# Layer 3 attention: output bias moved from TensorE matmuls to a GpSimd addition, and ScalarE's squares put behind its key copies

**Profile.** The page is one execution under the profiler, slowest core; times in us unless marked ns, Lnnn a source line. Parts: engine busy times, 40 slices in busy tenths (PEclk is TensorE's granted clock), DMA queues, the critical chain, the costliest instruction groups (busy, mean ns, idle before and its releaser), DMA issues.

```text
span 1571.9 us, 26699 instructions
## 1 busy us (share of the span) xinstructions
PE 1314.4 (84%) x7871; PEld 1045.0 (66%) x7872; DVE 872.1 (55%) x2484; ACT 709.2 (45%) x1693; POOL 393.8 (25%) x569
## 2 busy tenths in 40 slices
PE   7999967629989999999995999876409994899688
PEld 6999855317768998898985666555305663666455
DVE  3888856600016777777777266667502333787543
ACT  4666632314435666666662233343103331787331
POOL 1111223740004333333302000022260003775200
PEclk9999955559998999999995599987559996899689
DMA  8200010223320000000004000000022111000001
GB/s 195 100 0 0 1 41 24 84 91 96 113 61 21 15 12 12 13 10 13 13 1 167 1 10 7 3 1 24 7 69 78 40 42 27 18 17 8 0 15 40
DMA packets 56474, 58.55 MB, mean 37 GB/s; under 512 B 12658, under 2 KB 46371, under 8 KB 55267
## 3 DMA queue, kind: packets, MB, share of 16 engines
q1 hardware_dynamic: 50269, 45.20, 9.5%
q0 software_dynamic: 6144, 12.60, 2.8%
HBM read 35.91 MB, written 21.86 MB: 37 GB/s over the span
## 4 chain that ended last, share of the span: by engine, by line
PE 47%; issue 14%; DVE 7%; ACT 5%; POOL 3%; DVEq 1%; DMA 1%; POOLq 1%; ACTq 0%; SPq 0%
PE banks L378 9%; PE banks L1532 5%; PE banks L486 5%; PE banks L501 4%; PE banks L1989 4%; PE banks L1540 3%; POOL slots_x L1711 3%; PE banks L527 2%; PE banks L513 2%; PE banks L2007 2%; DVE sb_X L2120 2%; ACT sb_raw L1174 2%; PE banks L1389 1%; PE banks L1999 1%; PE banks L1506 1%
## 5 line engine op out<-in xcount | busy, mean ns | idle before, releaser
L378 PE MATMUL banks<-sb_ctxT,sb_fold 96*128 (+1 forms) x1536 | 251.3, 299 | 9.6 <-POOLq L288 9.0
L378 PEld LDWEIGHTS banks<-sb_ctxT,sb_fold 96*128 96x128 f32 x1536 | 218.0, 194 | 10.7 <-POOLq L288 9.2
L486 PE MATMUL banks<-sb_work 128*128 128x128 f32 x960 | 136.0, 278 | 2.0 <-issue 1.8
L320 POOL TENSOR_TENSOR sb_ve<-sb_mv,sb_epss 128x1 f32<-128x1 f32 (+1 forms) x104 | 20.7, 199 | 466.1 <-DVE sb_mv L315 466.1
L582 ACT COPY sb_work<-banks 128x256 f32<-128x256 f32 (+1 forms) x160 | 78.2, 489 | 106.2 <-PE banks L513 103.5
L486 PEld LDWEIGHTS banks<-sb_work 128*128 128x128 f32 x960 | 119.9, 191 | 4.8 <-issue 2.1
L1540 PEld LDWEIGHTS banks<-sb_w,sb_hid 128*128 128x128 f32 x704 | 88.4, 191 | 42.2 <-issue 25.9
L1711 POOL DMA_INDIRECT slots_x<-sb_xall,sb_raw x96 | 92.5, 964 | 83.5 <-DVE sb_raw L1786 29.4
L1532 PE MATMUL banks<-sb_xall,sb_w 128*128 (+1 forms) x224 | 110.9, 614 | 2.1 <-DVE sb_X L2093 1.2
L2120 DVE SCALAR_TENSOR_TENSOR sb_X<-banks,sb_gates,sb_X 128x128 f32 (+1 forms) x256 | 82.4, 349 | 45.3 <-PE banks L1540 29.0
L679 DVE TENSOR_REDUCE sb_top<-banks 128x6 f32<-128x462 f32 (+1 forms) x160 | 85.8, 536 | 38.5 <-PE banks L501 37.2
(11 more groups left out here) (254 smaller groups left out, 2741.2 us busy)
## 6 DMA issues: line engine op xcount, KB each, us to landing
slots_x<-sb_w SPq DMA_DIRECT2D x4, 1024.0 KB, 14.7
sb_w<-in_L_w SPq DMA_DIRECT2D x16, 256.0 KB, 3.0
sb_score<-slots_x SPq DMA_DIRECT2D x16, 256.0 KB, 2.8
slots_y<-sb_silu SPq DMA_DIRECT2D x16, 256.0 KB, 2.3
sb_raw<-in_L_w SPq DMA_DIRECT2D x1, 4096.0 KB, 14.3
sb_score<-slots_x SPq DMA_DIRECT2D x39, 64.0 KB, 1.8
slots_y<-sb_silu SPq DMA_DIRECT2D x39, 64.0 KB, 1.5
sb_fold<-in_L_w SPq DMA_DIRECT2D x1, 2048.0 KB, 19.0
```

The costliest lines, as they stand in the source:

```text
L378: ins = pe.matmul(dst[:, 2 * i * S2:2 * (i + 1) * S2], fold_w[:, (h + i) * P:(h + i + 1) * P], ctxT[:, ds(first_seq * S2, 2 * S2)], start= ...
L486: ins = pe.matmul(bank[7][:, 0:D], probsT[:, i * P:(i + 1) * P], vals[:, i * P:(i + 1) * P], start=(i == 0), stop=(i == a.wide // P - 1))
```

**Timings so far.**

| what | value |
|---|---|
| time, median of 3 runs | 1573.63 us (1571.15 to 1575.65) |
| time of the profiled execution, and its span | 1573.63 us, 1571.9 us |
| steady steps, 1352 to 1432 us: TensorE busy in 16 us | 14.87 to 15.11 us, granted clock 1.00 |
| the same, VectorE / ScalarE / GpSimd | 12.51 to 12.76 / 12.85 to 13.00 / 12.29 to 12.30 us |
| 1464 to 1480 us (the stage drains): TensorE busy | 11.66 us, granted clock 0.61 |
| bias matmuls (L1117) in the stage | 64 records, 16.1 us busy |

**Reference program.**

```python
def _L3_xattn_ref(x, latents, mask, ...):      # 2 heads of 64
    xn = layernorm(x, ln_x_g, ln_x_b)
    ln = layernorm(latents, ln_l_g, ln_l_b)
    q = ln @ Wq.T
    kv = jnp.concatenate([xn @ Wkv.T, ln @ Wlkv.T], axis=1)
    k, v = (kv[..., :INNER], kv[..., INNER:])
    q, k, v = (split_heads(q), split_heads(k), split_heads(v))
    qn = rmsnorm(q, qn_g) * SCALE
    kn = rmsnorm(k, kn_g)
    attn = jnp.einsum('bhid,bhjd->bhij', qn, kn)
    attn = jnp.where(full_mask[:, None, None, :], attn, -jnp.finfo(attn.dtype).max)
    attn = jax.nn.softmax(attn, axis=-1)
    out = jnp.einsum('bhij,bhjd->bhid', attn, v)
    out = out.transpose(0, 2, 1, 3).reshape(b, m, INNER)
    return out @ Wo.T + bo
...
x = x + _L3_xattn_ref(ctx_768, _layernorm(x, axis=-1), mask_BxS2_bk0, ...)
x = x + _L3_ffn_ref(_layernorm(x, axis=-1), ...)
```

**Modification.** TensorE no longer adds the bias: its two matmuls with the row of ones are gone, and the two output matmuls stand alone. GpSimd adds the bias to X instead, 128x256 values in a step, after VectorE has added the output; for that the bias is loaded to all 128 partitions, and GpSimd's loop runs two steps longer. ScalarE's Square activations stand behind the copies of queries and keys (L1189, L1190) instead of ahead of them.

```diff
@@ -1064,7 +1064,6 @@
         k_root = sr2[:, 0:4].rearrange("p (t h) -> p t h", t=2)
         powers = mhalf[:, 0:4].rearrange("p (t h) -> p t h", t=2)
         q_root = sb("q_root", [P, 2, 4])
-        l3bo = sb("l3bo", [1, D])
 
         def attn3_pe(pe):
 
@@ -1113,8 +1112,8 @@
                 if within(n, 3, N3 + 3):
                     pe.wait_ge(s.o_sb, n - 2)
                     for i in range(g3):
-                        pe.matmul(bank[7][:, i * P:(i + 1) * P], oT3[:, i * P:(i + 1) * P], wo3, start=True, stop=False)
-                        ins = pe.matmul(bank[7][:, i * P:(i + 1) * P], ones[0:1, :], l3bo[:, :], start=False, stop=True)
+                        ins = pe.matmul(bank[7][:, i * P:(i + 1) * P], oT3[:, i * P:(i + 1) * P], wo3,
+                                        start=True, stop=True)
                     ins.then_inc(s.y_ps, 1)
                 if within(n, 2, N3 + 2):
                     pe.wait_ge(s.probs, n - 1)
@@ -1175,12 +1174,6 @@
                                                        bias=neg3[:, k:k + 1], scale=q_root[:, u, k:k + 1],
                                                        accum_out=tot[:, k:k + 1])
                     ins.then_inc(s.ex, 1)
-                if within(n, 0, N3):
-                    act.wait_ge(s.qkv_ps, n + 1)
-                    at_least(act, s.ss, n)
-                    for i in range(g3):
-                        ins = nc.scalar.activation(sq[:, i * 256:(i + 1) * 256], bank[1 + i][:, 0:256], ACT.Square)
-                    ins.then_inc(s.sq, 1)
                 if within(n, 1, N3 + 1):
                     act.wait_ge(s.qkt_ps, n)
                     at_least(act, s.s_ps, n - 1)
@@ -1190,6 +1183,11 @@
                     nc.scalar.copy(k3[:, 1 - u, :, S2:KL], bank[3][:, 2 * P:4 * P].rearrange("p (t j) -> p t j", t=2))\
                         .then_inc(s.kt_sb, 1)
                 if within(n, 0, N3):
+                    act.wait_ge(s.qkv_ps, n + 1)
+                    at_least(act, s.ss, n)
+                    for i in range(g3):
+                        ins = nc.scalar.activation(sq[:, i * 256:(i + 1) * 256], bank[1 + i][:, 0:256], ACT.Square)
+                    ins.then_inc(s.sq, 1)
                     at_least(act, s.qkt_ps, n - 1)
                     nc.scalar.copy(qkn[:, u, :].rearrange("p (t h d) -> p t h d", t=2, h=4)[:, :, 0:2, :],
                                    qk_ps[:, :, 0:2, :]).then_inc(s.q_raw, 1)
@@ -1261,10 +1259,16 @@
                 if within(n, 1, N3 + 1):
                     at_least(pool, s.o_ps, n - 2)
                     pool.tensor_copy(vcs[:, 1 - u, :, :], vc[:, ds((n - 1) * g3, g3), :]).then_inc(s.xall, 1)
+                if within(n, 3, N3 + 3):
+
+                    pool.wait_ge(s.added, n - 2)
+                    x = X[:, ds((n - 3) * g3, g3), :]
+                    pool.tensor_tensor(x, x, l3bo[:, :].unsqueeze(1).to_broadcast([P, g3, D]), ALU.add)\
+                        .then_inc(s.x, 1)
                 if within(n, 0, N3 - 4):
                     gather(n + 4, u)
 
-            steps(pool, step, N3 + 1, 4, 5)
+            steps(pool, step, N3 + 3, 4, 7)
             phase_end(pool)
 
         def attn3_dve(dve):
@@ -1348,6 +1352,7 @@
             steps(dve, step, N3 + 3, 4, 7)
             phase_end(dve)
 
+        l3bo = sb("l3bo", [P, D])
 
 
         class Ffn:
@@ -2169,7 +2174,7 @@
             sp.dma_start(l3w[0:DC, 384:640], t["L3_wkv"]).then_inc(loads.l3, 16)
             sp.dma_start(l3w[:, 640:768], t["L3_wo"]).then_inc(loads.l3, 16)
             sp.dma_start(ctxn, t["ctx"].rearrange("b s c -> s b c")).then_inc(loads.ctxn, 16)
-            sp.dma_start(l3bo[:, :], t["L3_bo"]).then_inc(const.bias, 16)
+            sp.dma_start(l3bo[:, :], t["L3_bo"].partition_broadcast(P)).then_inc(const.bias, 16)
 
         block = ctx.enter_context(nc.Block())
 
@@ -2314,7 +2319,7 @@
         "L3_qn_g": np.tile(a["L3_xattn_qn_g"], 2).reshape(D, 1),
         "L3_kn_g": np.tile(a["L3_xattn_kn_g"], 2).reshape(D, 1),
         "L3_wl": np.concatenate([a["L3_xattn_Wq"], a["L3_xattn_Wlkv"]], 0).T,
-        "L3_wkv": a["L3_xattn_Wkv"].T, "L3_wo": a["L3_xattn_Wo"].T, "L3_bo": a["L3_xattn_bo"].reshape(1, D),
+        "L3_wkv": a["L3_xattn_Wkv"].T, "L3_wo": a["L3_xattn_Wo"].T, "L3_bo": a["L3_xattn_bo"],
         "L3_w1": np.concatenate([a["L3_ffn_w_gate"], a["L3_ffn_w_up"]], 0).T,
         "L3_w2": a["L3_ffn_w_down"].T.reshape(3, P, D).transpose(1, 0, 2),
     }
```

**Outcome.** The edit cost 0.99% of the run time.

The changed kernel takes 1589.21 us (median of 4 runs, 1585.36 to 1591.39) against 1573.43 us before: 1.0099 times as long, 95% interval 1.0078 to 1.012, or 15.8 us slower.

What follows compares the result with a forecast made beforehand. The prediction took a ring of ScalarE and TensorE (exponentials, copies, second transpose, products) to bound layer 3's attention steps, with the bias matmuls off it. It summed 1573.6 + 2 + 0.5 - 0.7 to about 1575.4 us, range 1571 to 1580.

Steps and rivals of the forecast that it cites:

- the squares behind the key copies delay the shift by about 0.65 us: Layer 3 attention, steady steps: sum, roots and shift about 0.65 us later, 0.5 us slack, 0.15 us a step left: +2 us.
- the addition costs about 0.5 us in all: Steady steps, GpSimd: new 128x256 addition of 0.5 to 0.9 us nearly fills 0.72 us of idle time: +0.5 us on average.
- a lower clock was a risk of the missing matmuls: Slow-side risk: a less busy TensorE is granted a lower clock than 1.00; slower by over 0.3% had chance 0.20.
- 1.5 us are saved at the end and 0.8 us given for the addition: End of the stage: two bias matmul groups of some 0.75 us saved, against about 0.8 us for GpSimd's addition: -0.7 us.
- The strongest way to the other side: Square in time, steps 0.5 us shorter: 12 steps give back 6 us, 1567 us; faster by over 0.3% had chance 0.14.

**Why the prediction was wrong.**

The forecast was 1575.4 us, with 1571 to 1580 as its range; the kernel took 1589.2 against 1573.4 us before.

**The main cause.** GpSimd's new addition of 128x256 values (0.72 us) starts in a regular step just as VectorE starts the shift, the small operation that turns the maxima of the scores into the bias of the exponentials. The shift reads two tensors from SBUF, and it does not end before the addition does: 0.78 us instead of 0.16. ScalarE's squares, now behind its key copies, had used up the slack of the shift, so this goes into the step in full: 8.72 us, against 8.09 us without the addition and 8.05 us before. With the addition left out the kernel took 1572.6 us, 0.9991 times the time before (0.9982 to 1.0001), with the squares late and the bias matmuls gone; so without the addition nothing is lost. But with the addition kept and the squares put back to their old place it took only 1.0029 times the time before: the large loss needs both. Three changes to the addition show how it acts. With the addition halved to 0.45 us, the shift took 0.51 us and the kernel 1.0034 times the time before. Moved earlier in the step, beside the maxima, which VectorE reads from PSUM, it left the shift at 0.16 us, and the ratio was 1.0024. With the addition left where it is, but the shift's maxima kept in PSUM, so that the shift reads only one tensor from SBUF, the shift took 0.16 us beside an addition of 0.72 us, and the ratio fell from 1.0099 to 1.005; what was left there is the longer end of the stage (below), one step of 10.0 us at a lower clock, and the normalisation behind the shift, which now took 1.01 instead of 0.59 us. The Trainium skill, "SBUF — State Buffer", section "Who interferes with whom", states this as a rule: VectorE's second input comes through a read interface that it shares with GpSimd, and of two instructions that want it one is blocked until the other is done. The shifts of 0.16, 0.51 and 0.78 us agree.

**That the squares behind the key copies delay the shift by about 0.65 us, and that 0.5 us of it is slack: right, but the price of the rest was too high.** From the first exponential to the sum of the squares it was 3.31 us before and is 3.94 us now, +0.63. Without the addition the regular step is 8.09 us, 0.04 us longer than before where the forecast had 0.15, and the twelve steady steps took 97.62 us against 96.78, +0.84, where the forecast had +2.

**That the addition costs about 0.5 us in all, since it just fits into GpSimd's idle time: wrong, and this is the step that failed.** Its length was forecast as 0.5 to 0.9 us and is 0.72, and GpSimd still stands idle for 1.0 us or more in a step, before it raises the norms to the power -1/2 (the roots). (The 0.72 us of idle time that the forecast counted was only its wait for the roots; busy for 12.3 us in 16, GpSimd had about 1.9 us a step in all.) The forecast asked only whether GpSimd has room and not which VectorE operation the addition would lie beside. The trace of the kernel before held the answer: in two of its steps, where a GpSimd copy of 0.31 us started with the shift, the shift took 0.34 and 0.32 us and ended with the copy.

The two delays fall on one chain, and only their sum counts. From the first exponential to the sum of the squares, and on over roots, scaled keys, mask and maxima to the end of the shift, it was 3.31 + 4.19 = 7.50 us before, in a step of 8.05: 0.55 us of slack. The late squares add 0.63, which gives 8.13, and the regular step without the addition was 8.09 us. From there the step grows by just what the shift does: with half the addition the shift is 0.35 us longer and the step 8.44 us, with all of it 0.62 us longer and the step 8.72 us. With the squares put back early the addition alone gives a mean step of 98.00 / 12 = 8.17 us, though by the same sum it should be free (7.50 + 0.54 = 8.04); that 0.1 us is not explained. So in the twelve steps each part alone costs 0.8 to 1.2 us, and both together 9.9 us.

**That a lower clock was a risk of the missing matmuls: the lower clock came, but with the matmuls put back it stayed.** Of those 9.9 us, 2.6 us come from four steps in which the score matmuls run at about half speed (2.4 to 2.9 instead of 1.55 us, steps of 9.02 to 9.66 instead of 8.72 us). With the bias matmuls put back beside everything else the slow steps stayed: the kernel took 1589.2 us, and over its twelve steps the granted clock was 0.94 with TensorE busy for 95.7 of 106.7 us. Without the bias matmuls and without the addition the clock was 1.00 with TensorE busy for 76.8 of 97.6 us, and with half the addition 1.00 with 77.5 of 101.1 us. The slow steps came with steps of 8.7 us, four or so in a trace, and one each in two of the traces with steps of 8.1 to 8.4 us (with the addition moved earlier, and with the maxima in PSUM). What brings the clock down in them is open. It is also open where the 4 us went by which the median lies above the profiled execution; the slower runs had a lower mean clock (0.863 to 0.867 against 0.868 to 0.87), which would fit more such steps, but none of them was profiled.

**That 1.5 us are saved at the end and 0.8 us given for the addition: the first about right, the second mis-sized.** With the bias matmuls put back the stretch at the end of the stage, from the start of GpSimd's last roots to VectorE's last addition, was 1.7 us longer (25.15 against 23.45 us), so that is what their absence saves. But the stage now ends on GpSimd, and its drain instruction lasts 3.46 us where the addition has 0.72 us to run: the next phase starts 3.96 us after VectorE's last addition starts, against 0.64 us before. That is 3.3 us where the forecast had 0.8. It is in every run that has the addition (3.70 us with half of it) and not in the one without (0.65 us). With the addition moved out of the shift's way the kernel took 1579.05 us, 6.5 us more than without the addition; half of that is this.

**The strongest way to the other side, that the step shrinks by the 0.5 us which the bias matmuls cost TensorE,** had no base: TensorE waits for the probabilities in every step, and taking the matmuls away turned about 1.0 us of work a step (16.1 us in 16 steps) into waiting. Put back, they cost nothing in the steady steps (106.68 against 106.72 us for the twelve).

**What to carry to other kernels.**

Before work is moved to an engine with idle time, look in the timeline at what the other engines do in that very moment: here a 0.72 us addition on GpSimd beside a 0.16 us VectorE operation with two SBUF inputs made the latter 0.78 us long. Look also for steps in which the collision has already happened by chance (0.34 us in this kernel before the change). Put such an addition beside VectorE operations that read PSUM, or keep one input of the small, urgent operation in PSUM. Add up all delays of a change along the same chain and compare the sum with its slack once, since 0.6 us and 0.6 us against 0.55 us of slack were 0.7 us a step together and about 0.1 us or less each alone. And look at the drain before you let GpSimd be the last engine at a barrier: here it cost 2.7 us beyond GpSimd's last instruction.

**What the runs showed of the hardware.**

- The record of a blocked operation does not show as idle time. The shift is written as busy for 0.78 us, and "DVE busy" rose by 4.5 us with the same instructions; by its start (1414.61, before GpSimd's 1414.65) it even seems to have been first. Only its length and the common end with GpSimd's record tell it. In one step the addition started 0.23 us ahead of the shift (1432.09 and 1432.32 us); the shift then took 0.51 us, and again the two ended together.
- The next VectorE operation takes the collision over if the first is out of it: the pair of normalisations behind the shift, each with one 128x128 tensor from SBUF, took 1.01 instead of 0.59 us when the shift no longer waited.
- GpSimd's drain at the phase's end took 3.46 us, 2.7 us more than the addition it had to wait for; VectorE's took 0.46 us.
- TensorE's granted clock fell for some microseconds in four of the steps of the changed kernel (0.60 to 0.71 over 4 us, 0.50 from 1402 to 1404 us). Before it fell TensorE had stood idle for 1.9 to 2.2 us, but idle times of 2.0 to 2.3 us in other steps had no fall behind them, and with the bias matmuls put back it fell as often behind idle times of 0.9 to 1.2 us. Over the twelve steps the mean busy share did not tell the two cases apart either: 77.5 of 101.1 us with half the addition at a clock of 1.00, 95.7 of 106.7 us with the bias matmuls put back at 0.94.
